# Attention phase of a two-layer decoder: where biases are waited for, the order of the first loads, the second unit's key norms, and eight weights turned on the host

## The diff under test

ScalarE, VectorE, TensorE and GpSimd no longer wait for the biases ahead of their lists, but in the first step that uses one (queries, keys and gates, output projection, x plus bias). SP waits for the attention weights after the first unit's loads, and then loads the second unit's x, xT and the first context before the third unit's x. The key norms of the second unit stand ahead of the first inverse on GpSimd. Eight weights of the later phases come in turned from the host and are loaded straight to where they are kept; their eight jobs on TensorE and ScalarE are gone, one of them, with the scale 0.25 of Wq, becomes a multiplication on VectorE. The eighteen jobs left stand in the first eighteen places, and the last mix stands behind the jobs of gate and up.

```diff
-           "jp": [5403, 5623, ..., 9143, 9363, ..., 10903],
-           "je": [5513, 5733, ..., 9253, 9473, ..., 11013]}
+           "jp": [5403, 5623, ..., 9143],
+           "je": [5513, 5733, ..., 9253]}
@@
-        square = {n: sb(n, [P, ND, D]) for n in ("wq", "wk", "wv", "wp", "xq", "xk", "xv", "xp", "wr", "wi")}
+        square = {n: sb(n, [P, ND, D]) for n in ("wr", "wi")}
@@
+        square_loads = [(K.Wq[:, :, :], A["WqT"]), (K.Wk[:, :, :], A["WkT"]), (K.Wv[:, :, :], A["WvT"]),
+                        (K.Wp[:, :, :], A["WpT"]), (K.Xq[:, :, :], A["XqT"]), (K.Xkv[:, :, 0:D], A["XkT"]),
+                        (K.Xkv[:, :, D:2 * D], A["XvT"]), (K.Xp[:, :, :], A["XpT"]),
+                        (square["wr"][:, :, :], A["L1_ffn_w_freq_real"]), (square["wi"][:, :, :], A["L1_ffn_w_freq_imag"])]
@@
-                    for name in list(turned)[2 * (n - 3):2 * (n - 3) + 2]:
-                        sp.dma_start(square[name][:, :, :], turned[name].rearrange("(k p) d -> p k d", p=P)
-                                     ).then_inc(s_lw, 16)
+                    for dst, w in square_loads[2 * (n - 3):2 * (n - 3) + 2]:
+                        sp.dma_start(dst, w.rearrange("(k p) d -> p k d", p=P)).then_inc(s_lw, 16)
@@ sync
             load_x(0)
             load_xT(0)
-            for u in range(1, FIRST_LOADS):
+            sp.wait_ge(s_w, 16 * WEIGHTS)
+            load_x(1)
+            load_xT(1)
+            load_ctx(0)
+            for u in range(2, FIRST_LOADS):
                 load_x(u)
-            load_xT(1)
             sp.wait_ge(s_c, CONSTS)
@@
-                      AT["load_ctx"]: load_ctx, AT["load_w"]: load_weights,
+                      AT["load_ctx"]: lambda u: load_ctx(u) if u else None, AT["load_w"]: load_weights,
@@ gpsimd
-            pool.wait_ge(s_b, 16 * BIASES)
             def plus_bias(u):
+                if u == 0:
+                    pool.wait_ge(s_b, 16 * BIASES)
             def invert(u):
+                if u == 0:
+                    key_norms(1)
-                      AT["xbo"]: plus_bias, AT["rk"]: key_norms, AT["invert"]: invert,
+                      AT["xbo"]: plus_bias, AT["rk"]: lambda u: key_norms(u) if u != 1 else None, AT["invert"]: invert,
@@ jobs
-        turn("wq", K.Wq[:, :, :], 0.25)
-        turn("wk", K.Wk[:, :, :])
-        turn("wv", K.Wv[:, :, :])
-        turn("wp", K.Wp[:, :, :])
-        turn("xq", K.Xq[:, :, :])
-        turn("xk", K.Xkv[:, :, 0:D])
-        turn("xv", K.Xkv[:, :, D:2 * D])
-        turn("xp", K.Xp[:, :, :])
-        mix([(t1, dft[:, 0]), (t2, dft[:, 2])], K.M, 1.0 / D)
         for w, out in ((gate, K.wg), (up, K.wu)):
...
+        mix([(t1, dft[:, 0]), (t2, dft[:, 2])], K.M, 1.0 / D)
@@ scalar
-            act.wait_ge(s_b, 16 * BIASES)
             def queries_out(u):
+                if u == 0:
+                    act.wait_ge(s_b, 16 * BIASES)
@@ vector
             def keys_gates(u):
+                if u == 0:
+                    dve.wait_ge(s_b, 16 * BIASES)
+                        dve.tensor_scalar(K.Wq[:, :, :], K.Wq[:, :, :], 0.25, None, ALU.mult).then_inc(s_qs[2], 1)
-            dve.wait_ge(s_b, 16 * BIASES)
@@ tensor
             def project_out(u):
+                if u == 0:
+                    pe.wait_ge(s_b, 16 * BIASES)
-            pe.wait_ge(s_b, 16 * BIASES)
@@ host
+    for name, of in (("WqT", "attn_Wq"), ("WkT", "attn_Wk"), ("WvT", "attn_Wv"), ("WpT", "attn_Wp"),
+                     ("XqT", "xattn_Wq"), ("XkT", "xattn_Wk"), ("XvT", "xattn_Wv"), ("XpT", "xattn_Wp")):
+        arrays["in_" + name] = np.ascontiguousarray(arrays["in_L1_" + of].reshape(D, D).T)
+        A[name] = nc.dram_tensor("in_" + name, (D, D), F32, kind="ExternalInput").ap()
```

More of the change, by code:

```diff
@@ L77, in phase_attention @@
            "load_w": 5, "kept": 4103, "quantise": 4192,
-           "jp": [5403, 5623, 5843, 6063, 6283, 6503, 6723, 6943, 7163, 7383, 7603, 7823, 8043, 8263, 8483, 8703, 8923, 9143, 9363, 9583, 9803, 10023, 10243, 10463, 10683, 10903],
-           "je": [5513, 5733, 5953, 6173, 6393, 6613, 6833, 7053, 7273, 7493, 7713, 7933, 8153, 8373, 8593, 8813, 9033, 9253, 9473, 9693, 9913, 10133, 10353, 10573, 10793, 11013]}
+           "jp": [5403, 5623, 5843, 6063, 6283, 6503, 6723, 6943, 7163, 7383, 7603, 7823, 8043, 8263, 8483, 8703, 8923, 9143],
+           "je": [5513, 5733, 5953, 6173, 6393, 6613, 6833, 7053, 7273, 7493, 7713, 7933, 8153, 8373, 8593, 8813, 9033, 9253]}
     PERIOD = 2938
@@ L300, in phase_attention @@
                  (K.focus[:, :], A["L1_xattn_focusing_factor"]), (K.rank[:, 0, :], A["rank"])]
-        OTHERS = len(turned) + 3 + len(small)
+        OTHERS = len(square_loads) + 3 + len(small)
         @block.sync
@@ L1195, in step @@
                         pe.wait_ge(s_lw, 16 * OTHERS)
-                        for q, last in zip(s_qs, (12, 12, 6 + ND + 1)):
+                        for q, last in zip(s_qs, (12, 12, 6 + ND + 2)):
                             pe.wait_ge(q, last)
```

## What the kernel has to compute

```python
x = x + _L0_attn_ref(_layernorm(x), Wq, bq, Wk, bk, Wv, bv, Wa, ba, Wb, bb, Wg, bg, Wo, bo)
x = x + _L0_xattn_ref(_layernorm(x), ctx_1024)
x = x + _L0_ffn_ref(_layernorm(x), clip_x, clip_down, w_gate, w_up, w_down)
x = x + _L1_attn_ref(_layernorm(x), Wq, bq, Wk, bk, Wv, bv, Wp, bp)
x = x + _L1_xattn_ref(_layernorm(x), ctx_1024, ctx_1024, Wq, Wk, Wv, Wp, focusing_factor)
x = x + _L1_ffn_ref(_layernorm(x), w_freq_real, w_freq_imag, bias)

# _L0_attn_ref: x is 64 x 256 x 256, 128 channels
q = x @ Wq + bq
kr = x @ Wk + bk
k = kr / jnp.maximum(jnp.linalg.norm(kr, axis=-1, keepdims=True), 1e-12)
def step(S, inp):
    Sk = jnp.einsum('bij,bj->bi', S, k_t)
    S_new = a * (S - b * (Sk[:, :, None] * k_t[:, None, :])) + b * (v_t[:, :, None] * k_t[:, None, :])
    o = jnp.einsum('bi,bij->bj', q_t, S_new) * g_t

# _L1_attn_ref and _L1_xattn_ref use 256 x 256 weights turned
q = jnp.einsum('bsd,hed->bhse', x, Wq) + bq        # k and v alike
out @ Wp.T + bp
q, k, v = q @ Wq.T, k @ Wk.T, v @ Wv.T             # y @ Wp.T behind it
```

## The kernel as it stood

| stretch (us) | PE busy | DVE busy | ACT busy | POOL busy | PEclk |
|---|---|---|---|---|---|
| 0 to 46 | 21.29 | 13.68 | 8.87 | 9.75 | 1.00 |
| 46 to 93 | 33.31 | 17.69 | 20.06 | 28.68 | 0.85 |
| 93 to 140 | 46.51 | 31.08 | 25.56 | 25.59 | 1.00 |
| 900 to 1000 | 97.89 | 58.14 | 53.30 | 46.07 | 1.00 |
| 1000 to 1100 | 71.33 | 64.19 | 58.47 | 15.22 | 0.88 |
| whole span | 1561.3 | 1281.3 | 960.4 | 681.8 | 0.935 |

### Its profile

One profiled execution on the slowest core, in us unless ns is written; L12 is line 12 of the kernel. 1 busy time (PEld: TensorE's weight loads), 2 busy tenths in 40 slices (PEclk: granted clock), 3 DMA queues, 4 the chain that ended last, 5 costly groups with the idle time before them and its releaser, 6 DMA issues. The chain is left out here.

```text
span 1861.8 us, 31574 instructions; the slowest of 8 cores (1849.9 to 1861.8 us)
## 1 busy us (share of the span) xinstructions
PE 1561.3 (84%) x10074; PEld 1200.3 (64%) x10074; DVE 1281.3 (69%) x3595; ACT 960.4 (52%) x2447; POOL 681.8 (37%) x1574
## 2 busy tenths in 40 slices
PE   4799999999999999999999588885477777766546
PEld 4588888888888888888887234442355555534445
DVE  3367777777777676777754599998366666536795
ACT  2455565555555565555545578885134444434241
POOL 2656556565656556565642111110311121100101
PEclk9899999999999999999999799998598999976777
DMA  4344435333333323333311452221100110001000
GB/s 109 101 118 124 131 94 118 82 95 82 103 86 87 103 74 99 80 94 85 100 52 34 138 160 75 69 68 40 44 8 22 42 51 7 7 12 37 23 23 23
DMA packets 222100, 135.01 MB, mean 73 GB/s; under 512 B 76104, under 2 KB 220656, under 8 KB 221936
## 3 DMA queue, kind: packets, MB, share of 16 engines
q1 hardware_dynamic: 220272, 132.14, 25.3%
q10 hardware_dynamic: 1664, 0.86, 0.2%
HBM read 92.58 MB, written 40.37 MB: 71 GB/s over the span
## 5 line engine op out<-in xcount | busy, mean ns | idle before, releaser
L1016 PE MATMUL a_f<-a_xT,a_Wqgv 128*128 128x256 f32 x768 | 179.0, 383 | 0.1
L1016 PEld LDWEIGHTS a_f<-a_xT,a_Wqgv 128*128 128x128 f32 x768 | 141.1, 190 | 23.1 <-issue 6.3
L753 DVE BATCH_NORM_STATS2 a_stats<-a_x 128x6 f32<-128x256 f32 x384 | 134.0, 412 | 21.7 <-DMA a_Wo<-in_L_attn_Wo 21.7
L1335 ACT ACTIVATE b_si<-b_g,b_sg 128x512 f32<-128x512 f32 x192 | 127.5, 683 | 41.2 <-PE b_g L1415 35.3
L1379 DVE SCALAR_TENSOR_TENSOR b_h<-b_u,b_su,b_si 128x512 f32<-128x512 f32 x192 | 134.0, 733 | 20.3 <-ACT b_si L1335 19.7
L1415 PE MATMUL b_g<-b_xT,k_wg 128*128 128x512 bf16 (+1 forms) x384 | 117.9, 389 | 30.7 <-ACT b_xT L1317 16.5
L448 POOL TENSOR_TENSOR a_rstd<-a_mv,a_lneps 128x4 f32<-128x4 f32 x96 | 19.3, 201 | 326.0 <-DVE a_mv L761 325.3
L483 POOL TENSOR_TENSOR a_Xb<-a_Xb,a_outer 32x14 f32<-32x14 f32 (+6 forms) x448 | 114.1, 255 | 35.1
L479 POOL TENSOR_TENSOR a_outer<-a_Xb,a_Gb 32x14 f32<-32x14 f32 (+6 forms) x448 | 112.2, 251 | 35.3
L1415 PE MATMUL b_u<-b_xT,k_wu 128*128 128x512 bf16 (+1 forms) x384 | 116.2, 385 | 0.0
L1368 DVE TENSOR_REDUCE b_parts<-b_h 128x1 f32<-128x1024 f32 x96 | 115.0, 1199 | 0.0
(11 more groups left out here) (373 smaller groups left out, 4251.4 us busy)
## 6 DMA issues: line engine op xcount, KB each, us to landing
a_x<-in_x SPq DMA_DIRECT2D x64, 256.0 KB, 4.4
a_xT<-in_xT SPq DMA_DIRECT2D x64, 256.0 KB, 5.0
xn_scratch<-a_xno SPq DMA_DIRECT2D x64, 256.0 KB, 2.2
b_x<-xn_scratch SPq DMA_DIRECT2D x32, 512.0 KB, 3.7
a_U_rows<-a_U SPq DMA_DIRECT2D x64, 128.0 KB
a_N<-a_N_rows SPq DMA_DIRECT2D x32, 256.0 KB, 3.0
a_M<-a_M_rows SPq DMA_DIRECT2D x32, 256.0 KB, 3.4
h_scratch<-b_h SPq DMA_DIRECT2D x8, 768.0 KB, 6.0
```

The source lines that it names most:

```text
L753: dve.bn_stats(stats[n][p][:, t, :], x[s][:, t, :]).then_inc(s_st[n], 1)
L1016: last = pe.matmul(bank[:, at:at + T], Wqgv[:, m, k, :], xT[s][:, k, :], start=k == 0, stop=k == ND - 1)
L1335: act.activation(si[n % BANKS][0:m, :], gate[n % BANKS][0:m, :], ACT.Silu, scale=sg[0:m, j:j + 1]).then_inc(s_si, 1)
```

## Forecast, written ahead of the run

Loads were taken to bound the attention phase ahead of the first product, and TensorE from about 65 us to its end. Savings of 10.3 + 1 + 3.5, about 15 us, gave 1850.5 us, range 1843 to 1862.

## Timing with the edit

New time over old: 0.9949, so faster.

The changed kernel takes 1855.22 us (median of 10 runs, 1852.42 to 1866.24), the kernel before, measured beside it, 1868.92 us. The ratio is 0.9949 with a 95% interval of 0.9925 to 0.9972: about 9.5 us less (5 to 14), clear of noise and within 2%. The highest times of the kernel before, near 2000 us, are disturbed runs and are not in the ratio. Predicted were 1850.5 us, 1843 to 1862.

A forecast was written before the change was run, and what follows sets the result against it.

The forecast's parts named there:

- The start: Ahead of TensorE's first product in the attention phase: dropping the wait for the last bias transfer at 21.71 us gives 10.3 us.
- the last weight landing at 11.4 us: Attention weight loads ahead of the first product: last issued at about 5.1 us, landing 6.3 us later.
- no new wait would appear at the biases' first use: After the first product: biases are first needed about 9 us behind it, so their step should not wait.
- the later loads of x: Loads issued behind the weights: needed about 11 us after the first product, so nothing should wait for them.
- The way to be slower that the prediction named: Loads and scratch zeros delay U's first rows; first inverse no earlier, later stage at lower clock: about 1872 us; no separate chance.
- The key norms: At the first inverse: only turning the second unit's keys moves ahead of the wait; at most 1.3 us, say 1.
- The turned weights: Attention phase, where TensorE is the bound: eight products leave it, 0.44 us each back to back, so 3.5 us.
- The copies on ScalarE: Copies belonging to the eight weights: already hidden; the multiplication added on VectorE takes under 1 us.
- the later phases, which only move: After the attention phase: the same work is done, only shifted in time.
- The sum: Whole kernel: 10.3 + 1 + 3.5, about 15 us less.

## Afterwards

### Why the prediction was right, and where it was not

**The main cause.** The kernel is faster because TensorE's first products no longer wait for biases that they do not use: they start when the last of the attention weights lands, in the mean of the eight cores at 14.26 us instead of 20.35, and of the 7.7 us by which the attention phase ends earlier 6.1 are there already. With the bias waits moved and nothing else, the start came 4.5 us earlier and the phase end 4.8. With the first unit's xT (0.5 MB) also held back behind the weights, the start came another 2.75 us earlier than in the changed kernel and the phase end 4.1. The start goes one for one into the end, as closely as parts that vary by up to 4 us between cores let one see. The traces show this; with the bias waits moved alone the device time, 0.997 of before (0.9926 to 1.0014), is not clear of noise.

**The start was mis-sized.** The prediction gave it 10.3 us, with the last weight landing at 11.4 us; the core whose trace it was read from measured 6.2. The landing was built from the median of three issues, 6.3 us, added to the issue of the last. The wait ends with the slowest of the three, and the trace of the kernel before had that too, in the view of the tile `a_Wqgv` on the same core (its last line):

```profile
DMA to landing us min/median/max: 5.3/6.3/9.6
```

5.1 and 9.6 make 14.7 us, and 21.7 less 14.7 is 7.0. In the profiled run of the changed kernel the slowest weight of this core took 10.4 us, hence 6.2. The forecast also left out that the order of the loads moves this landing. In the mean of the eight cores the slowest weight landed 10.2 to 10.8 us behind the last issue in the three kernels with the old order, and 9.1 in the changed kernel (8.6 in the same kernel with idle transposes added at the end of the phase). The new order so accounts for the remaining 1.6 us of the mean start (15.90 us with the bias waits alone, 14.26 with all), give or take the half microsecond between the last two; it was not tried alone.

That no new wait would appear at the biases' first use, 9 us behind the first product, was misread, without harm: in the kernel before GpSimd adds a bias to x at 24.87 us, 3.2 us behind the first product. In the changed kernel it waits 1.8 to 5.4 us there (3.91 on this core), but its next step comes much later. At the later loads of x VectorE shows no wait, as forecast. The way to be slower that the prediction named did not come about: on this core the first rows of U are stored 18.4 us behind the first product, 19.4 before.

**The load order works through sharing.** The weights go out on ScalarE's queue and xT on SP's. Holding the first xT back moved the landing of the last weight from 9.1 to 6.4 us behind its issue. The Trainium skill says, under "Queues, rings and completion order" of its page "DMA: Bandwidth & Descriptors", that each DMA engine takes turns between the queue rows it has work for; the runs fit that: the weights' own queue was not touched and its loads landed 2.7 us sooner. Which part of the path the two queues share to this effect, no run separates.

**The key norms.** Forecast was 1 us, at most 1.3, from turning the second unit's keys ahead of the first inverse. The keys are turned early, as expected, and the half product behind them then waits 13.74 us for the inverse on one core. Before, it came 4.24 to 4.30 us behind the fetch of the inverse's second array on six of the eight cores, right behind the turning, though the array had landed 3.2 to 4.2 us behind that fetch. Now it comes when the array lands, 3.83 us behind the fetch in the mean of all eight cores, against 4.39: about 0.6 us saved there. From the first product to the half product only 0.3 us are left (42.95 to 42.66), which does not stand out from a spread of 1.7 us between cores. So the wait behind this step was read rightly, and its size lies below the forecast; the norms were not tried alone.

**The turned weights were over-sized.** Forecast were 3.5 us, eight products of 0.44 us in a stretch that TensorE bounds. But the jobs (the turning and mixing of weights, spread over places in the last unit) fill their places in order, and the eighteen left took the first eighteen: in the stretch where TensorE is full nearly the same number of products remained (31.38 to 31.23 us), and what went were the last eight places, where the last unit's chain of waits sets the pace. There the gain was 1.9 us; the other 1.5 became waiting. It then cost a wait of 1.72 us without work, after which the granted clock fell to 0.50 (core 3) and the phase's last product took 3.46 us in the mean in place of 2.44: 1.0 us given back. With 17 idle transposes in the waits there the clock stayed at 1.00 and the product took 1.96 us. The Trainium skill's page "TensorE: Matmul & The Clock Gate" says, under "What's actually happening", that the engine is throttled by default and activity releases it; the rows agree, with 0.50 behind the empty wait and 1.00 behind the filled one. With the turned weights alone the kernel took 1.0029 of the time before (0.9995 to 1.0063).

The copies on ScalarE were taken to be hidden, and no run tried them alone; the multiplication that VectorE got in their place took 0.42 us at 533 us, and no engine waited for it there.

**The sum.** The direction held, and so did the later phases, which only move (823.6 us behind the phase end in both, in the mean). The sum of 15 us was too large: 7.7 us by the traces, 9.5 (5 to 14) by the device times, with 4 us missing at the start and 2.5 at the jobs. The time fell into the range because the range was wide, 19 us, and not because the sum was right: all three terms were too large, and none made up for another.

### What to carry to other kernels

A wait for several loads ends with the slowest of them, so take the maximum to landing and not the median, and look at more than one core. Before counting removed work as time, see which places in the order become empty: of work taken from a chain of waits a part only becomes waiting, and on TensorE it can cost the clock of the product behind it. Where a start waits for small loads, hold back the large ones that are not yet wanted, even those of another queue.

### What the runs showed of the hardware

The fall of the granted clock behind a short wait was not expected. In the changed kernel TensorE had 1.72 us without a product, two turns of the exponentials, and 0.35 us more without work between them, and the product behind took 3.12 to 3.65 us on all eight cores; on core 3 the granted clock was 0.50 in its second half. In the kernel before, with a job between the second turn and the product and waits of 0.74, 0.35 and 0.40 us, five of eight cores kept the clock (1.99 us) and three did not (2.69 to 3.65). The fall is likely in such a place and not certain: without the jobs it came on 23 of 24 cores in three kernels (one core took 1.96 us with the first xT held back), with them on 7 of 16 in two, and with the waits filled on none of eight. In the middle of the phase of the changed kernel, from 300 to 600 us, the granted clock was 1.00 on all eight cores at once with TensorE busy for 295 to 296 of 300 us.
